# Sandwich layer on eight cores: attention with three score buffers, and its extra matmuls and sums in larger blocks

**Trace summary.** How to read it: one execution, slowest core, us unless ns; L and a number is a source line. 1 busy time by engine, 2 the same in 40 slices (tenths; PEclk the granted TensorE clock), 3 DMA queues, 4 the chain that set the end, 5 groups by cost and what they waited for, 6 DMA issues and landing times.

```text
span 2478.8 us, 36193 instructions; the slowest of 8 cores (2455.2 to 2478.8 us)
## 1 busy us (share of the span) xinstructions
PE 2218.6 (90%) x13262; PEld 885.4 (36%) x13440; DVE 1043.3 (42%) x1471; ACT 1191.2 (48%) x1265; POOL 121.4 (5%) x191
## 2 busy tenths in 40 slices
PE   3534589999999999998699999999999999999998
PEld 2423333333322222222222222234444444444443
DVE  3423454645556565546635445342360123220013
ACT  5425348888888788787588888850000000000000
POOL 0000000000000011002200000000000000000000
PEclk9866889999999999999799999999999999999999
DMA  8575446667479867685645444554452223342231
GB/s 233 159 178 178 152 88 135 138 159 162 79 180 240 158 122 138 114 144 135 163 97 111 101 99 103 112 128 131 85 187 77 77 102 135 103 153 85 77 111 68
DMA packets 77211, 322.23 MB, mean 130 GB/s; under 512 B 8944, under 2 KB 8944, under 8 KB 65264
## 3 DMA queue, kind: packets, MB, share of 16 engines
q0 software_dynamic: 26352, 120.63, 28.8%
q1 hardware_dynamic: 47232, 174.12, 20.8%
q10 hardware_dynamic: 3456, 25.17, 2.7%
HBM read 359.76 MB, written 65.01 MB: 171 GB/s over the span
## 4 chain that ended last, share of the span: by engine, by line
PE 84%; DMA 7%; DVE 5%; issue 3%; ACT 1%; POOL 0%; SPq 0%; DVEq 0%; ACTq 0%; POOLq 0%
PE P L478 18%; PE P L584 16%; PE P L495 13%; PE P L510 11%; PE P L519 6%; DMA xb<-x 5%; PE P L452 5%; PE P L461 4%; PE P L440 3%; PE P L432 2%; PE P L564 2%; PE P L413 2%; PE P L399 1%; PE P L387 1%; DVE xn L723 1%
## 5 line engine op out<-in xcount | busy, mean ns | idle before, releaser
L647 ACT ACTIVATE ex<-P 128x1024 bf16<-128x1024 f32 x1024 | 1041.4, 1024 | 276.1 <-PE P L495 275.9
L478 PE MATMUL P<-xn2T,upb 128*128 128x512 bf16 x1971 | 461.5, 380 | 11.2 <-ACT ex L647 3.2
L601 ACT ACTIVATE agg<-agg,epsb 128x1 f32<-128x1 f32 x24 | 7.0, 294 | 821.1 <-DVE agg L868 630.9
L510 PE MATMUL P<-ex,VT 128*64 128x512 bf16 x2048 | 322.2, 395 | 6.7 <-DVE pvs L789 6.6
L478 PEld LDWEIGHTS P<-xn2T,upb 128*128 128x128 fp8e4 x2048 | 186.9, 98 | 244.4 <-issue 41.4
L495 PE MATMUL P<-QB,KT 64*128 64x512 bf16 x1024 | 202.6, 393 | 13.7 <-ACT ex L647 11.6
L519 PE MATMUL P<-ex,ones 128*32 128x512 bf16 x2048 | 206.1, 392 | 0.0
L495 PE MATMUL P<-QA,KT 64*128 64x512 bf16 x1024 | 200.3, 388 | 5.1 <-DVE KT L710 3.3
L387 PE MATMUL P<-id_bf,xn 128*128 128x128 bf16 x512 | 42.2, 248 | 180.5 <-DVE xn L723 180.5
L584 PE MATMUL P<-dnb,hid_a 128*128 128x512 fp8e4 x896 | 195.7, 379 | 2.9 <-DVE y L779 1.7
L818 DVE TENSOR_SCALAR f0o<-f0i 128x2048 fp8e4<-128x2048 bf16 x128 | 157.1, 1227 | 22.7 <-DVE f0i L814 22.4
(11 more groups left out here) (110 smaller groups left out, 2045.9 us busy)
## 6 DMA issues: line engine op xcount, KB each, us to landing
xb<-x SPq DMA_DIRECT2D x32, 1024.0 KB, 13.4
f0i<-upw POOLq DMA_DIRECT2D x64, 512.0 KB, 7.6
f0i<-dnw POOLq DMA_DIRECT2D x64, 512.0 KB, 6.2
upb<-scr_up SPq DMA_DIRECT2D x64, 512.0 KB, 4.0
dnb<-scr_dn SPq DMA_DIRECT2D x56, 512.0 KB, 3.6
R<-xnsp SPq DMA_DIRECT2D x10, 2048.0 KB, 10.2
wq<-wq POOLq DMA_DIRECT2D x32, 512.0 KB, 6.9
scr_up<-f0o SPq DMA_DIRECT2D x64, 256.0 KB, 3.6
```

Of the source, the lines that this page charges most:

```text
L478: m = e.matmul(dst, upb[L % 4][:, (b % 2) * 2048 + k * 128:(b % 2) * 2048 + (k + 1) * 128], xn2T[:, k * 512:(k + 1) * 512], start=(k == 0) ...
L510: t = e.matmul(P[64 * h:64 * h + 64, 2048:2560], VT[:, pp * 4096 + kc * 128 + 64 * h:pp * 4096 + kc * 128 + 64 * h + 64], ex[:, (m % RING) ...
L647: e.activation(ex[:, (n % RING) * 1024:(n % RING + 1) * 1024], P[:, (n % 2) * 1024:(n % 2 + 1) * 1024], AF.Exp, bias=-20.0, scale=0.125).t ...
```

**Old kernel.**

| quantity | value |
|---|---|
| median of 3 runs (lowest to highest) | 2480.0 us (2467.77 to 2736.42) |
| profiled execution | 2480.18 us |
| its span, slowest core | 2478.8 us |
| TensorE matmul, busy | 2218.6 us (90%) |
| VectorE, busy | 1043.3 us (42%) |
| ScalarE, busy | 1191.2 us (48%) |
| 430 to 700 us: TensorE busy, ScalarE busy, DMA share | 267.25 of 270 us, 221.13 us, 0.61 |
| 700 to 1000 us: the same | 287.85 of 300 us, 241.95 us, 0.81 |
| 1430 to 1620 us: the same | 186.97 of 190 us, 157.95 us, 0.52 |

**Reference program.**

```python
x = x + _layernorm(attn(_layernorm(x), wq, wk, wv, wo))
x = x + _layernorm(ffn(_layernorm(x), up_weight, down_weight, ...))
# attn: x [2, 4096, 2048], 32 query heads, 8 key/value heads of 64
q, k = _rope(x @ wq), _rope(x @ wk)
scores = jnp.einsum('bqgrd,bkgd->bgrqk', q, k) * scale
attn = jax.nn.softmax(scores, axis=-1)
out = jnp.einsum('bgrqk,bkgd->bqgrd', attn, x @ wv) @ wo
# ffn, with 8192 hidden units: weights are replaced by their signs
hidden = jax.nn.relu(jnp.einsum('bsd,hd->bsh', x, sign(up_weight)) * up_scale)
out = jnp.einsum('bsh,dh->bsd', hidden, sign(down_weight)) * down_scale * output_scale
```

**Modification.** Scores get three pairs of PSUM banks (banks 0 to 5) in place of two. The attention product has bank 6; the extra chains and the sums of the denominators share bank 7. The loop goes by pairs of steps and by windows of eight steps. In a window TensorE issues the scores of two steps, eight extra matmuls, two scores, the values of four steps, two scores, eight extra matmuls, two scores, the values of four steps, and the sums of all eight steps; every window holds at most one chain of 16 extra matmuls (or two transposing chains). The sums of the four windows of a unit are added on VectorE in place of PSUM. There are 11 buffers of exponentials in place of 6, and one buffer for the rotary embedding in place of two. The transposes of the second normalized input write bf16 and go eight to a chain. The loads of tables are issued later and the first loads of wv and wk wait for the first tiles of x. Other buffers move in SBUF.

```diff
 STEPS = 1024
-RING = 6
+WINDOWS = 128
+RING = 11
...
 def plan():
 
     chains = [("q", 0, 0)]
+    room = [[] for _ in range(WINDOWS)]
+    when = {}
+
+    def put(ch, w):
+        room[w].append(len(chains))
+        when[ch] = w
+        chains.append(ch)
+
+    w = 0
     for j, gr in enumerate(PASS1):
-        chains += [("q", 0, j + 1), ("k", 2, gr), ("v", gr, 0), ("v", gr, 1)]
+        for ch in (("q", 0, j + 1), ("k", 2, gr), ("v", gr, 0), ("v", gr, 1)):
+            put(ch, w)
+            w += 1
     for j, gr in enumerate(PASS2):
-        chains.append(("k", 3, gr))
+        put(("k", 3, gr), w)
+        w += 1
         if j < 7:
-            chains.append(("q", 0, 9 + j))
-    chains += [("q", 1, pi) for pi in range(16)]
-    chains += [("w", s, tl) for s in range(4) for tl in range(4)]
-    chains += [("t", tl, b) for tl in range(4) for b in range(4)]
-    chains += [("u", 0, hc) for hc in range(64)]
-    work = [[] for _ in range(STEPS)]
-    done = [[] for _ in range(STEPS)]
-    when = {chains[0]: -1}
-    c, k = 1, 0
-    for n in range(STEPS):
-        room = 0 if n % 2 or (n >= 256 and n % 32 == 0) else 4
-        while room and c < len(chains):
-            kind, a, b = chains[c]
-            if k == 0:
-                if kind == "w" and n < 526:
-                    break
-                if kind == "t" and n < when["w", 3, a] + 17:
-                    break
-                if kind == "u" and b == 0 and n < when["t", 3, 3] + 4:
-                    break
-            work[n].append((c, k))
-            k += 1
-            room -= 1
-            if k == (1 if kind == "t" else 16):
-                done[n].append(c)
-                when[chains[c]] = n
-                c, k = c + 1, 0
-    rest = c if k == 0 else c + 1
-    tail = [] if k == 0 else [(c, i) for i in range(k, 16)]
+            put(("q", 0, 9 + j), w)
+            w += 1
+    for pi in range(16):
+        put(("q", 1, pi), w + (1 if pi == 15 else 0))
+        w += 1
+    w = 66
+    for s in range(4):
+        for tl in range(4):
+            put(("w", s, tl), w)
+            w += 1
+    for tl in range(4):
+        for b in range(2):
+            put(("t", tl, b), when["w", 3, tl] + 4)
+    w = when["t", 3, 1] + 1
+    for hc in range(64):
+        if w < WINDOWS:
+            put(("u", 0, hc), w)
+        else:
+            chains.append(("u", 0, hc))
+        w += 1
+    rest = 1 + sum(len(r) for r in room)
     chains += [("w", 4 + s, tl) for s in range(4) for tl in range(4)]
-    chains += [("t", 4 + tl, b) for tl in range(4) for b in range(4)]
+    chains += [("t", 4 + tl, b) for tl in range(4) for b in range(2)]
     chains += [("u", 1, hc) for hc in range(64)]
-    return chains, work, done, when, tail, rest
+    return chains, room, when, rest
...
+    ex = [at("ex%d" % i, o, 1024, BF16)
+          for i, o in enumerate((128, 130, 132, 134, 136, 138, 174, 188, 190, 203.25, 205.25))]
...
-        return 6 + c % 2
+        if c >= REST:
+            return 4 + c % 2
+        return 7
...
-            if i % 4 == 1:
-                if j >= 2:
-                    e.wait_ge(S["ro"], 2 * (j - 1))
-                e.dma_start(out=tab[j % 2][:], in_=tabs[gr * 128:(gr + 1) * 128, :]
-                            ).then_inc(S["tb%d" % (j % 2)], 16)
-        for n in range(STEPS):
+            if i % 4 == 1 and i >= 5:
+                table(e, j - 1)
+        table(e, 7)
...
+    def table(e, j):
+        if j >= 2:
+            e.wait_ge(S["ro"], 2 * (j - 1))
+        e.dma_start(out=tab[j % 2][:], in_=tabs[ORDER[j] * 128:(ORDER[j] + 1) * 128, :]
+                    ).then_inc(S["tb%d" % (j % 2)], 16)
...
         e.dma_start(out=id_bf[:], in_=ident[:]).then_inc(S["c_id"], 16)
+        e.wait_ge(S["xl0"], 16)
         e.dma_start(out=wv_sb[0][:], in_=wv[0:128, :]).then_inc(S["w_v01"], 16)
+        e.wait_ge(S["xl1"], 16)
         e.dma_start(out=wk_sb[0][:], in_=wk[0:128, :]).then_inc(S["w_k01"], 16)
...
-                elif c >= 2:
+                elif c >= REST:
                     e.wait_ge(S["fev"], c - 1)
+                elif c >= 1:
+                    e.wait_ge(S["fev"], c)
...
-                for j in range(4):
-                    dc = 4 * b + j
-                    m = e.matmul(dst[:, j * 128:(j + 1) * 128], xn2[a][:, dc * 128:(dc + 1) * 128],
-                                 id_bf[:], start=True, stop=True)
+                for j in range(8):
+                    dc = 8 * b + j
+                    m = e.transpose(dst.bitcast(BF16)[:, j * 128:(j + 1) * 128],
+                                    xn2[a][:, dc * 128:(dc + 1) * 128], id_bf[:])
...
-            b = (m % 2) * 1024
+            b = (m % 3) * 1024
...
         def values(n):
             u, s = n // 32, n % 32
             pp = (u % 16) // 4
-            if s == 1 and u >= 1:
+            if s == 0 and u >= 1:
                 e.wait_ge(S["pvev"], u)
-            if s % 4 == 1 and u == 8:
+            if u == 8:
                 e.wait_ge(S["fev"], NO["v", KEYS[s] // 4, 1] + 1)
-            for m in (n - 1, n):
+            for m in range(n, n + 4):
                 kc = KEYS[m % 32]
                 for h in range(2):
-                    t = e.matmul(P[64 * h:64 * h + 64, 2048:2560],
+                    t = e.matmul(P[64 * h:64 * h + 64, 3072:3584],
                                  VT[:, pp * 4096 + kc * 128 + 64 * h:pp * 4096 + kc * 128 + 64 * h + 64],
-                                 ex[:, (m % RING) * 1024 + h * 512:(m % RING) * 1024 + (h + 1) * 512],
+                                 ex[m % RING][:, h * 512:(h + 1) * 512],
                                  start=(m % 32 == 0), stop=(m % 32 == 31))
             t.then_inc(S["pv"], 1)
-            if s == 1 and u >= 1:
-                e.wait_ge(S["smev"], u)
-            for i in range(4):
-                m, h = n - 1 + i % 2, i // 2
-                t = e.matmul(P[32 * i:32 * i + 32, 2560:3072], ones[:, 32 * i:32 * i + 32],
-                             ex[:, (m % RING) * 1024 + h * 512:(m % RING) * 1024 + (h + 1) * 512],
-                             start=(s == 1), stop=(s == 31))
+
+        def sums(w):
+            e.wait_ge(S["fev"], 1 + sum(len(ROOM[v]) for v in range(w + 1)))
+            for m in range(8 * w, 8 * w + 8, 2):
+                for i in range(4):
+                    t = e.matmul(P[32 * i:32 * i + 32, 3584:4096], ones[:, 32 * i:32 * i + 32],
+                                 ex[(m + i % 2) % RING][:, (i // 2) * 512:(i // 2 + 1) * 512],
+                                 start=(m % 8 == 0), stop=(m % 8 == 6))
             t.then_inc(S["sm"], 1)
+
+        def behind(w, half):
+            for c in ROOM[w]:
+                if half == 0 and c == ROOM[w][0] and w >= 1:
+                    e.wait_ge(S["smev"], w)
+                if CH[c][0] == "t":
+                    if CH[c][2] == half:
+                        fill(c, 0)
+                else:
+                    for k in range(8 * half, 8 * half + 8):
+                        fill(c, k)
-        score(0)
-        score(1)
-        for n in range(STEPS):
-            e.wait_ge(S["ex"], n + 1)
-            if n + 2 < STEPS:
-                score(n + 2)
-            if n % 2 == 1:
-                values(n)
-            for c, k in WORK[n]:
-                fill(c, k)
-        for c, k in TAIL:
-            fill(c, k)
+        for m in range(3):
+            score(m)
+        for p in range(STEPS // 2):
+            w, j = p // 4, p % 4
+            for m in (2 * p + 3, 2 * p + 4):
+                if m < STEPS:
+                    e.wait_ge(S["ex"], m - 2)
+                    score(m)
+            if j % 2 == 0:
+                behind(w, j // 2)
+            else:
+                e.wait_ge(S["ex"], 2 * p + 2)
+                values(2 * p - 2)
+            if j == 3:
+                if not ROOM[w]:
+                    e.wait_ge(S["smev"], w)
+                sums(w)
...
             if n >= RING:
-                e.wait_ge(S["sm"], (n - RING) // 2 + 1)
-            e.activation(ex[:, (n % RING) * 1024:(n % RING + 1) * 1024],
-                         P[:, (n % 2) * 1024:(n % 2 + 1) * 1024], AF.Exp,
+                e.wait_ge(S["sm"], (n - RING) // 8 + 1)
+            e.activation(ex[n % RING][:], P[:, (n % 3) * 1024:(n % 3 + 1) * 1024], AF.Exp,
                          bias=-20.0, scale=0.125).then_inc(S["ex"], 1)
...
-            t = rt[k % 2]
+            t = rt
+            if k >= 1:
+                e.wait_ge(S["ro"], k)
...
         def take(u):
-            e.wait_ge(S["pv"], 16 * (u + 1))
-            e.tensor_copy(pvs[:], bank(4)).then_inc(S["pvev"], 1)
-            e.wait_ge(S["sm"], 16 * (u + 1))
-            e.tensor_copy(sms[:], bank(5)).then_inc(S["smev"], 1)
+            e.wait_ge(S["pv"], 8 * (u + 1))
+            if u >= 1:
+                e.wait_ge(S["ao"], u)
+            e.tensor_copy(pvs[:], bank(6)).then_inc(S["pvev"], 1)
+
+        def take_sums(w):
+            e.wait_ge(S["sm"], w + 1)
```

(180 more changed lines are left out.)

**Forecast.** TensorE was taken to set the pace in attention, with ScalarE waiting. 2480 - 155 (fewer block changes) + 65 (shared bank) + 10 (denser transfers) - 10 (first loads, moved chains) = 2390 us, between 2330 and 2450.

**After the run.** The kernel now needs 5.2% less time.

The kernel after takes 2350.28 us (median of 4 runs, 2345.01 to 2350.47) against 2481.37 us for the kernel before. The ratio is 0.9484 with a 95% interval of 0.9443 to 0.9525: 131 us less. One of the four executions of the kernel before, 2736.42 us, was in a slow state, and the ratio leaves it out. The profiled execution took 2350.47 us; its slowest core has a span of 2349.1 us.

The account below looks back on a forecast made before the run.

Parts of the forecast that it names:

- the reordered first loads and two more chains done inside attention give about 10: First loads and chains moved into attention: together they save about 10 us.
- The price of a change of block: TensorE in attention: each change of kind costs about 0.11 us; 11 fewer per window, 128 windows, save about 155 us.
- What came back: Bank shared by extra chains and sums: TensorE waits for VectorE, 0.9 us in 47 windows, 0.3 in 81, about 65 us.
- Denser transfers: Transfers becoming denser may cost another 10 us.
- kept off the path: Attention: a window takes 8.8 us, above 8.2 us of eight exponentials, so the third score buffer keeps ScalarE from limiting.
- The strongest way to the other side: Shared bank: a VectorE wait of 1.5 us in every window returns 190 us, giving about 2515 us.
- floor of 8.2 us for eight exponentials: ScalarE in attention: an exponential needs 1.02 us, eight of them 8.2 us a window.

**Why the prediction was right in the time and wrong in the cause.**

The prediction was 2390 us, between 2330 and 2450, faster by over 2% with a chance of 0.83; measured were 2350.28 us. Time and direction were within what was said. The sum behind it was not: two of its terms were mis-sized, and the larger error was in the term that it hardly looked at.

**The main cause of the gain is the order of the first loads, not the order of attention.** With the reordered first loads alone the kernel before took 0.9596 of its time (0.9533 to 0.9658), about 100 us less; with the new attention alone 0.9829 (0.9778 to 0.9881), about 43 us less. The step that failed is "the reordered first loads and two more chains done inside attention give about 10". The prediction saw no more in it than a better order of the very first tiles. What it does is take a wait out of an in-order queue: a table load waited six times, 125.6 us in all, for VectorE to finish older keys, and the loads of x stood behind it in SyncE's queue. With the tables issued four tiles later, the same waits came to 8.6 us, and attention began at about 250 us in place of 348 us. Moving the tables alone gave 0.9625 (0.9552 to 0.9698), so the other part, the held-back loads of wv and wk, has no effect that these runs can tell from zero. The prediction did not price the waits of the queue that issues the loads, though the trace of before has them.

**The price of a change of block was right.** The prediction took 0.11 us for each change of kind, 20 changes per window of eight steps before and 9 after, and so 8.8 us a window in place of 10.0. In a kernel that let the sums accumulate in the bank of the attention product, so that the chains of extra matmuls had their bank alone (no denominators were computed in it), the new order of blocks ran a window in 8.76 us. The loop of that kernel was 1179.1 us against 1305.6 before, 126 us less. A window's gain of 10.0 - 8.76 = 1.24 us would be 159 us in 128 windows. Where the other 33 us are is not shown. TensorE's waits in the loop, about 54 us in that kernel against about 48 before, are a small part; besides, not every window was a full one, for in the plan of before 31 of the 512 pairs of steps have no extra matmuls, and in that of after 3 of the 128 windows. No run separates the larger blocks from the third pair of score banks and the added buffers that they need.

The loss at a change goes together with a change of the shape in which a block uses the array: in the rows of a timeline 128\*128 for the extra matmuls, 64\*128 for scores, 128\*64 for values and 128\*32 for sums. Where only the operands change, the rows show no loss. TensorE's timeline of after in the first stage has keys, transposes and values behind one another, all 128\*128:

```profile
227.70 3.62 PE L425 MATMUL P<-xnT,wk 128*128 128x512 bf16 x16
231.16 1.06 PE L399 MATMUL P<-id_bf,xn 128*128 128x128 bf16 x16
232.05 1.91 PE L411 MATMUL P<-wv,R 128*128 128x256 bf16 x16
```

The first block takes 3.46 us from start to start, which is 16 x 0.216 us with nothing left over. The Trainium skill says in "TensorEngine Tiling (Array Packing)", section "Key Properties", that changing the tiling mode, and not merely the tile, drains TensorE. This case's rows agree: about 0.1 us at each change of shape, none at a change of operands. That it is the shape which costs, and not another difference between the blocks, is argued from these rows; no run changed the shape alone.

**What came back was under-sized.** The prediction named the bank that extra chains and sums share, and gave it about 65 us: 0.9 us in the 47 windows with rotary chains (queries and keys) and 0.3 us in the other 81. The trace of after has 119.2 us of waiting for the copy of the sums, and the kernel that put the sums into the other bank was 103 us faster than after, 2247.24 us. The estimate for the plain windows was the wrong one: the waits in front of rotary chains (L446 and L466 in the kernel after) come to 43.1 us, 0.9 each, and all others to 76.1 us, where the prediction had 24. In the windows of the feed-forward's first part the wait is 22.6 us over 32 windows where the sums are added and 6.0 over 10 where they are copied, 0.68 us each. VectorE need not be late for that. Its timeline of after shows one such case (start us, us, engine, line, operation, operands, count, [idle before, releaser]):

```profile
888.24 0.69 DVE L834 TENSOR_TENSOR sms<-sms,P 128x512 f32<-128x512 f32 x1 [3.19 <-PE P L534]
```

VectorE had been idle for 3.19 us and waited for the sums. In TensorE's timeline the block behind the sums starts at 887.98 us, the addition runs from 888.24 to 888.93, and the extra matmuls that wait for it start at 889.36 us: 0.26 us to hand over, 0.69 of work, 0.43 to hand back, together 1.38 us, and only one block of scores of 0.6 us to cover it. The operation alone would be nearly covered; the prediction's 0.3 us for such a window leaves no room for both hand-overs.

In four windows VectorE was late, and they cost 23.8 us of the 119.2 (10.1 once, 13.7 in three). The longest wait, 10.1 us, was for a copy that started at 1072.99 us; in VectorE's program it stood behind an operation of the second normalization, which had waited for GpSimd:

```profile
1068.87 2.47 DVE L879 BATCH_NORM_STATS2 bns<-y 128x6 f32<-128x512 f32 x4 [6.69 <-POOL y L360]
```

**The other terms.** Denser transfers were to cost 10 us; TensorE's waits in the loop of after name one for a weight load, 5.9 us, and one of 3.4 us for an eviction that stood on VectorE behind another weight load, so that is about the size. The part behind attention is 8.1 us shorter; the plan of before has 644 matmuls of the feed-forward's first product in the loop and that of after 672, and these 28 account for 28 x 0.216 = 6.0 us. And ScalarE was indeed kept off the path, with 7.7 us of TensorE's waiting for exponentials in the loop. The strongest way to the other side, 1.5 us of waiting in every window, did not come: 119.2 us over 128 windows is 0.93.

In short, the loops and spans of the profiled executions give this account: 99.0 us less ahead of attention, 126.5 less in the loop by the new order without the shared bank, 103.9 given back by the shared bank, and 8.1 less behind attention, together 129.7. The prediction had 155 less from the blocks, 65 given back, 10 for denser transfers and 10 less from the first loads and the moved chains. The two large errors, in the first loads and in the shared bank, had opposite signs; that the total missed by only 40 us is luck.

**What to carry to other kernels.**

A queue that issues loads in order is itself a stage of the pipeline: ask for its own waits, and put no load with a late condition ahead of loads that could go at once. When the order of work is changed to make blocks larger, list the buffers that now have to change hands between two engines inside a block, and price each by the operation and both hand-overs, not by the operation alone. And a gain of the expected size does not show that it came from the expected place; undo the small parts of a change one at a time.

**What the runs showed of the hardware.**

One thing had not been expected. The mean exponential takes about 1.025 us in both kernels, but several in a row take less than the sum. ScalarE's timeline of after (same columns as VectorE's above):

```profile
880.86 7.44 ACT L678 ACTIVATE ex<-P 128x1024 bf16<-128x1024 f32 x8 [0.84 <-PE P L509]
```

Eight take 7.44 us, so with the last at 1.025 us the starts lie (7.44 - 1.025)/7 = 0.916 us apart. That puts the lowest time of 1024 exponentials at about 938 us, an estimate from this row, and not at the 1050 us that 1024 durations make. The Trainium skill gives in "ScalarE: Activation LUTs", section "What ACT_TABLE_LOAD costs", an overlap of about 93 ns for ACTIVATEs back to back; the row here gives about 0.11 us (1.025 - 0.916). The prediction's floor of 8.2 us for eight exponentials was therefore too high by about 0.9 us, which changed nothing, since TensorE's 8.76 us lie above both.
